# CIN recommendation tower on one core: the last group of layer 1 as three F32R products

## What was changed

Group 6, the last of layer 1, is from quad 5 on also the sum of three F32R products. ScalarE makes its high part at slot 6 of the quad and puts it where the high part of group 0 lay; VectorE makes its low part at slot 8; TensorE uses both at slot 11, as before. The low parts of the factors now lie over the factors themselves and are made in two places, for groups 0 and 1 and for group 6.

```diff
--- before.py
+++ after.py
@@ -52,7 +52,11 @@
 HALF_PARTS = (0, 2, 4, 7)
 
 
-SPLIT_FROM, SPLIT_GROUPS = 5, PAIRS[0][1]
+SPLIT_FROM, SPLIT_PAIRS = 5, (PAIRS[0], PAIRS[3])
+SPLIT_PLACE = {g: k for k, g in enumerate(g for first, end in SPLIT_PAIRS for g in range(first, end))}
+SPLIT_GROUPS = len(SPLIT_PLACE)
+
+K0_LOWS_AT = {(4 * SPLIT_FROM - 6, 9): 0, (4 * SPLIT_FROM - 4, 1): 1}
 
 
 NA = [5] * BLOCKS
@@ -105,7 +109,7 @@
 
 
 FRONT = {"first": (-17,), "pair": (-14, -1, 2, 5), "layer1": (1, 3, 5, 7, 8, 10, 11), "scalars": (17,),
-         "ec": (17,), "x1_high": (12,), "x1_low": (13,), "z1": (14,), "rows_high": (-9,), "rows_low": (-6,)}
+         "ec": (17,), "x1_high": (12,), "x1_low": (13,), "z1": (14,), "rows_high": (-9, 6), "rows_low": (-6, 8)}
 FRONT_OF_2 = {"first": (1,), "pair": (3, 6, 9, 11), "layer1": (9, 11, 13, 15, 17, 19, 20), "scalars": (4,),
               "ec": (5,), "x1_high": (21,), "x1_low": (22,), "z1": (23,)}
 FRONT_OF_3 = {"first": (-8,), "pair": (-6, -2, 2, 6), "layer1": (1, 3, 5, 7, 8, 10, 11), "scalars": (-3,),
@@ -198,10 +202,11 @@
         rotated_odd, rotated_late = shared("rotated1", [P, GROUPS + 1, QC])
         rotated = [rotated_even, rotated_odd]
         rows_low = [late_low, rotated_late]
-        rows_high = sb("rows_high", [GP, SPLIT_GROUPS, QC], F32R)
-        k0s = sb("k0s", [GP, GROUPS, P])
+
+        rows_high = sb("rows_high", [GP, max(end - first for first, end in SPLIT_PAIRS), QC], F32R)
+
+        k0s, k0l = shared("k0s", [GP, GROUPS, P])
         k0h = sb("k0h", [GP, SPLIT_GROUPS, P], F32R)
-        k0l = sb("k0l", [GP, SPLIT_GROUPS, P], F32R)
         x1h = [sb(f"x1h{i}", [P, QC], F32R) for i in range(2)]
         x1l = [sb(f"x1l{i}", [P, QC], F32R) for i in range(2)]
         ec = [sb(f"ec{i}", [P, JB, M]) for i in range(4)]
@@ -557,16 +562,20 @@
                     grams = grams_before(place("layer1", 0, v))
                     if grams:
                         pe.wait_ge(upper_out, grams)
-                if n >= SPLIT_FROM and g < SPLIT_GROUPS:
-                    pe.wait_ge(k0l_ready, 1)
-                    pe.wait_ge(rows_low_ready, n - SPLIT_FROM + 1)
-                    nc.tensor.matmul(x1_ps[:], k0h[:, g, :], rows_high[:, g, :], start=(g == 0), stop=False)
-                    nc.tensor.matmul(x1_ps[:], k0l[:, g, :], rows_high[:, g, :], start=False, stop=False)
-                    nc.tensor.matmul(x1_ps[:], k0h[:, g, :], rows_low[n % 2][0:GP, g, :], start=False, stop=False)\
+                start, stop = g == 0, g == GROUPS - 1
+                if n >= SPLIT_FROM and g in SPLIT_PLACE:
+                    k = SPLIT_PLACE[g]
+                    i = 0 if g < SPLIT_PAIRS[0][1] else 1
+                    pe.wait_ge(k0l_ready, i + 1)
+                    pe.wait_ge(rows_low_ready, len(SPLIT_PAIRS) * (n - SPLIT_FROM) + i + 1)
+                    high = rows_high[:, g - SPLIT_PAIRS[i][0], :]
+                    nc.tensor.matmul(x1_ps[:], k0h[:, k, :], high, start=start, stop=False)
+                    nc.tensor.matmul(x1_ps[:], k0l[:, g, :], high, start=False, stop=False)
+                    nc.tensor.matmul(x1_ps[:], k0h[:, k, :], rows_low[n % 2][0:GP, g, :], start=False, stop=stop)\
                         .then_inc(l1_step, 1)
                     return
                 nc.tensor.matmul(x1_ps[:, at:at + cols], k0s[:, g, :], rotated[n % 2][0:GP, g, at:at + cols],
-                                 start=(g == 0), stop=(g == GROUPS - 1)).then_inc(l1_step, 1)
+                                 start=start, stop=stop).then_inc(l1_step, 1)
 
             def layer2(kind, b, c, met=set()):
                 n, j, v = b // JB, b % JB, UNIT_OF_BLOCK[b]
@@ -714,11 +723,13 @@
                     act.wait_ge(ec_ready, 1 + sum(place("ec", 0, w) < here for w in range(1, len(UNITS))))
                 nc.scalar.copy(f_ps[0:GP, 0:cols], rotated[n % 2][0:GP, FIRST, at:at + cols]).then_inc(first_copied, 1)
 
-            def take_rows(v):
-                n, at, cols = UNITS[v]
-                act.wait_ge(pair_ready, len(PAIRS) * v + 1)
-                act.wait_ge(l1_step, GROUPS * (v - 1) + SPLIT_GROUPS)
-                nc.scalar.copy(rows_high[:], rotated[n % 2][0:GP, 0:SPLIT_GROUPS, :]).then_inc(rows_high_ready, 1)
+            def take_rows(v, i):
+                n, at, cols = UNITS[v]
+                first, end = SPLIT_PAIRS[i]
+                act.wait_ge(pair_ready, len(PAIRS) * v + PAIRS.index(SPLIT_PAIRS[i]) + 1)
+
+                act.wait_ge(l1_step, GROUPS * v + (SPLIT_PAIRS[0][1] if i else 0))
+                nc.scalar.copy(rows_high[:, 0:end - first, :], rotated[n % 2][0:GP, first:end, :]).then_inc(rows_high_ready, 1)
 
             def take_scalars(v):
                 n, at, cols = UNITS[v]
@@ -825,10 +836,12 @@
                         elif name == "x1_high":
                             take_x1(v)
                         elif name == "rows_high":
-                            take_rows(v)
+                            take_rows(v, i)
                     if (b, u) == (4, 0):
                         act.wait_ge(k0_ready, 1)
-                        nc.scalar.copy(k0h[:], k0s[:, 0:SPLIT_GROUPS, :]).then_inc(k0h_ready, 1)
+                        for first, end in SPLIT_PAIRS:
+                            last = nc.scalar.copy(k0h[:, SPLIT_PLACE[first]:SPLIT_PLACE[end - 1] + 1, :], k0s[:, first:end, :])
+                        last.then_inc(k0h_ready, 1)
                     if (b, u) in HIGHS_AT:
                         split(HIGHS_AT[b, u])
             def take_layer(done):
@@ -883,11 +896,13 @@
                 nc.vector.tensor_tensor(x1l[n % 2][:, at:at + cols], x1_ps[:, at:at + cols],
                                         x1h[n % 2][:, at:at + cols].bitcast(F32), ALU.subtract).then_inc(x1l_ready, 1)
 
-            def take_rows(v):
-                n, at, cols = UNITS[v]
-                dve.wait_ge(rows_high_ready, n - SPLIT_FROM + 1)
-                nc.vector.tensor_tensor(rows_low[n % 2][0:GP, 0:SPLIT_GROUPS, :], rotated[n % 2][0:GP, 0:SPLIT_GROUPS, :],
-                                        rows_high[:].bitcast(F32), ALU.subtract).then_inc(rows_low_ready, 1)
+            def take_rows(v, i):
+                n, at, cols = UNITS[v]
+                first, end = SPLIT_PAIRS[i]
+                dve.wait_ge(rows_high_ready, len(SPLIT_PAIRS) * (n - SPLIT_FROM) + i + 1)
+                nc.vector.tensor_tensor(rows_low[n % 2][0:GP, first:end, :], rotated[n % 2][0:GP, first:end, :],
+                                        rows_high[:, 0:end - first, :].bitcast(F32),
+                                        ALU.subtract).then_inc(rows_low_ready, 1)
 
             def take_z1(v):
                 n, at, cols = UNITS[v]
@@ -971,11 +986,14 @@
                         elif name == "z1":
                             take_z1(v)
                         elif name == "rows_low":
-                            take_rows(v)
-                    if (b, u) == (4, 4):
+                            take_rows(v, i)
+                    if (b, u) in K0_LOWS_AT:
+                        first, end = SPLIT_PAIRS[K0_LOWS_AT[b, u]]
                         dve.wait_ge(k0h_ready, 1)
-                        nc.vector.tensor_tensor(k0l[:], k0s[:, 0:SPLIT_GROUPS, :], k0h[:].bitcast(F32), ALU.subtract)\
-                            .then_inc(k0l_ready, 1)
+                        dve.wait_ge(l1_step, GROUPS * (SPLIT_FROM + 1))
+                        rows = slice(SPLIT_PLACE[first], SPLIT_PLACE[end - 1] + 1)
+                        nc.vector.tensor_tensor(k0l[:, first:end, :], k0s[:, first:end, :], k0h[:, rows, :].bitcast(F32),
+                                                ALU.subtract).then_inc(k0l_ready, 1)
                     if (b, u) in LOWS_AT:
                         split(LOWS_AT[b, u])
             merge(BLOCKS - 1)
```

## The program it belongs to

```python
x = x0                                   # e: 1024 x 40 x 16, gathered from 40 tables
for k in (k0, k1, k2):                   # k0: 128x40x40, k1: 128x128x40, k2: 128x128x40
    x = jnp.einsum('bhd,bmd,ohm->bod', x, x0, k)
    outputs.append(jnp.sum(x, axis=-1))
...
h = jnp.concatenate([z, dense_ctx], axis=1)
h = jnp.maximum(h @ W_top1 + b_top1, 0.0)
h = jnp.maximum(h @ W_top2 + b_top2, 0.0)
y = h @ W_top3
```

## Where the time went without the edit

| what | value |
|---|---|
| median of 3 runs (lowest, highest) | 1268.14 us (1267.74, 1268.6) |
| the profiled execution: time, span | 1268.26 us, 1266.5 us |
| TensorE (PE) busy, share of the span | 1233.1 us, 97% |
| VectorE (DVE) busy | 1051.1 us, 83% |
| GpSimd (POOL) busy | 994.6 us, 79% |
| ScalarE (ACT) busy | 884.7 us, 70% |
| chain that ended last | PE 87%, POOL 4%, DVE 4% |
| granted TensorE clock | 9 or more tenths in all 40 slices |

### One profiled run, no edit

One profiled execution on the slowest core, in us unless ns is written; L12 is line 12 of the kernel. 1 busy time (PEld: TensorE's weight loads), 2 busy tenths in 40 slices (PEclk: granted clock), 3 DMA queues, 4 the chain that ended last, 5 costly groups with the idle time before them and its releaser, 6 DMA issues.

```text
span 1266.5 us, 20890 instructions
## 1 busy us (share of the span) xinstructions
PE 1233.1 (97%) x5536; PEld 947.1 (75%) x5536; DVE 1051.1 (83%) x2970; ACT 884.7 (70%) x2837; POOL 994.6 (79%) x843
## 2 busy tenths in 40 slices
PE   2999999999999999999999999999999999999999
PEld 1776777777778777777777777777778877787777
DVE  4898899898875989989984898999896689878973
ACT  4665777777755777777873778777774777758872
POOL 7878898888975889988884898888886688856640
PEclk9999999999999999999999999999999999999999
DMA  6423632233330333332222332222333023332000
GB/s 175 101 63 85 154 68 59 68 73 72 72 72 3 72 72 72 72 72 68 53 51 47 71 68 56 48 60 63 70 72 72 15 63 68 72 70 55 4 1 1
DMA packets 130303, 81.37 MB, mean 64 GB/s; under 512 B 91255, under 2 KB 98935, under 8 KB 130056
## 3 DMA queue, kind: packets, MB, share of 16 engines
q1 hardware_dynamic: 119794, 77.27, 25.6%
q0 software_dynamic: 10240, 2.64, 2.8%
q10 hardware_dynamic: 150, 0.12, 0.0%
HBM read 73.42 MB, written 3.94 MB: 61 GB/s over the span
## 4 chain that ended last, share of the span: by engine, by line
PE 87%; POOL 4%; DVE 4%; issue 2%; DMA 2%; ACT 1%; SPq 0%; POOLq 0%; DVEq 0%; ACTq 0%
PE y_dve L589 11%; PE y_act L589 10%; PE y_dve L590 10%; PE y_dve L591 10%; PE y_act L590 10%; PE y_act L591 10%; PE x_ps L568 10%; PE g_ps L633 6%; DVE partial L916 2%; POOL partial L519 2%; POOL e L479 2%; PE g_ps L619 2%; PE f_ps L619 1%; DVE x L928 1%; PE x_ps L564 1%
## 5 line engine op out<-in xcount | busy, mean ns | idle before, releaser
L750 ACT ACTIVATE scaled<-y_act,ec 128x128 f32<-128x128 f32 x2556 | 725.7, 386 | 312.0 <-PE y_act L591 311.3
L916 DVE SCALAR_TENSOR_TENSOR partial<-y_dve,ec,partial 128x128 f32<-128x128 f32 x2544 | 696.4, 341 | 169.2 <-PE y_dve L591 128.6
L519 POOL TENSOR_TENSOR partial<-partial,scaled 128x512 f32<-128x512 f32 x383 | 517.5, 1351 | 85.0 <-ACT scaled L750 57.4
L479 POOL DMA_INDIRECT e<-in_table,ids_all x320 | 306.2, 957 | 58.1 <-issue 24.1
L589 PE MATMUL y_dve<-k1h,x1h 128*128 128x512 f32 x641 | 295.9, 462 | 3.0 <-DVE partial L916 1.8
L589 PE MATMUL y_act<-k1h,x1h 128*128 128x512 f32 x639 | 281.8, 441 | 1.8 <-issue 1.2
L590 PE MATMUL y_dve<-k1l,x1h 128*128 128x512 f32 x641 | 250.7, 391 | 0.0
L591 PE MATMUL y_dve<-k1h,x1l 128*128 128x512 f32 x641 | 250.0, 390 | 0.0
L590 PE MATMUL y_act<-k1l,x1h 128*128 128x512 f32 x639 | 249.8, 391 | 0.0
L591 PE MATMUL y_act<-k1h,x1l 128*128 128x512 f32 x639 | 249.1, 390 | 0.0
L519 POOL TENSOR_TENSOR partial<-scaled 128x512 f32<-128x512 f32 x128 | 166.9, 1304 | 82.4 <-ACT scaled L750 74.5
(11 more groups left out here) (142 smaller groups left out, 779.4 us busy)
## 6 DMA issues: line engine op xcount, KB each, us to landing
rotated<-e_rows SPq DMA_DIRECT2D x93, 560.0 KB
rotated<-e_rows SPq DMA_DIRECT2D x93, 80.0 KB
e<-in_table,ids_all POOLq DMA_INDIRECT x320, 6.2
ebd<-ec SPq DMA_DIRECT2D x256, 10.0 KB
G<-in_k_t SPq DMA_DIRECT2D x5, 512.0 KB, 5.6
k<-in_k_t SPq DMA_DIRECT2D x1, 2560.0 KB, 16.3
e_rows<-e SPq DMA_DIRECT2D x31, 80.0 KB, 2.4
e_rows<-e SPq DMA_DIRECT2D x31, 40.0 KB, 2.9
```

Of the source, the lines that this page charges most:

```text
L479: pool.indirect_dma_start(e[n % 3][:, g * D:(g + 1) * D], None, table, bass.IndirectOffsetOnAxis(ap=ids_all[:, n, g:g + 1], axis=0))\
L519: nc.gpsimd.tensor_tensor(into, first, scaled[:, i % RING, :], ALU.add).then_inc(sum_step, 1)
L750: ins = nc.scalar.activation(scaled[:, i % RING, k * P:(k + 1) * P], y_act[i % YA][:, k * P:(k + 1) * P], ACT.Copy, scale=ec[n % 4][:, j, ...
L916: nc.vector.scalar_tensor_tensor(out=into, in0=y_dve[i % YD][:, k * P:(k + 1) * P], scalar=ec[n % 4][:, j, m:m + 1], in1=into if c else su ...
```

## A guess before measuring

TensorE, busy for 97% of the span and 87% of the chain, was taken to bound the kernel. 4.4 us saved, with 1.5 to 2 us given back in waits, made some 2.7 us faster: 1265.4 us, between 1263.2 and 1269.0 us.

## On the chip

About level: a run takes 0.28% more time than it did.

The changed kernel takes 1272.17 us (median of 8 runs, 1271.36 to 1275.38), the kernel before, in the same rounds, 1268.16 us. The ratio is 1.0028, with a 95% interval of 1.0018 to 1.0038: 0.28% slower, and outside the range that was given.

A forecast was written before the change was run, and what follows sets the result against it.

The forecast's parts named there:

- TensorE bounds the kernel, and three F32R products cost 0.16 us less than one F32 product: Group 6 of layer 1 on TensorE, quads 5 to 31: 27 x 0.16 us = 4.4 us less, if nothing waits.
- The low part would be ready at 637.3, just ahead of 637.41, when TensorE wants it: VectorE's slot 8 chunk ends about 636.5, the low part follows at 637.3, so TensorE need not wait at group 6.
- z1 would end 0.4 us later, and the gram matmuls would wait 0.1 us: After 0.45 us of VectorE idle time, z1 ends at 642.7; gram matmuls come at 642.58, so wait about 0.1 us.
- half of a 1.64 us subtraction: VectorE's added subtraction of 512 columns at slot 8 was put at about 0.82 us.
- the wait per quad: TensorE waits about 0.1 us in most quads; 1.5 to 2 us of the saving is given back.
- no wait is left with layer 3: Where layer 3 stretches the slots, said to be one quad in four, TensorE has no wait left.
- ScalarE would absorb its copy: ScalarE's copy at slot 6 waits for the last product of rows; busy for only 70%, ScalarE should absorb it.
- The strongest other way: VectorE later: TensorE waits 6 to 8 us at group 6 or gram matmuls; chance of over 0.2% slower: 0.11.

## Review

### Why the prediction was wrong

The prediction said 1265.4 us, 0.2% faster; the kernel took 1272.17 us, 0.28% slower. The main cause is VectorE's new subtraction, 0.67 us in each of 27 quads, in a row of work whose end TensorE has to await: with it alone left out the same TensorE work took 1265.23 us, 0.40% faster than the kernel before, and with it left in, but group 6 again one F32 product, the time was that of the change (ratio 1.0029 against 1.0028). As long as VectorE's row sets the pace, the saving on TensorE is worth nothing.

- **TensorE bounds the kernel, and three F32R products cost 0.16 us less than one F32 product.** The size was right: 0.70 against 0.86 us in the chain, 27 x 0.165 = 4.4 us (the 0.16 that stood in the sum makes 4.3). Without the subtraction the kernel was 4.0 to 4.4 us faster than the one before, so this shows in full or nearly so, and neither the three products nor the new place of the low factors in memory, which that kernel keeps, costs time. That TensorE bounds the kernel was right only to within some tenths of a microsecond a quad: busy for 97% of the span, it met VectorE's work at the gram matmuls with nothing to spare before the change, and at group 6 as well after it.
- **The low part would be ready at 637.3, just ahead of 637.41, when TensorE wants it.** This failed. The two numbers come from two views of the profile. The chain gives a matmul's start some 0.13 to 0.16 us later than the timeline does (the gram matmul at 642.74 and at 642.61), and VectorE's ends came from the timeline. And the step from VectorE's end to TensorE's start was taken as nothing: it is 0.14 us (in the timeline the subtraction, 638.62 and 0.67 us long, ends at 639.29):

```profile
639.43 0.47 PE L572 MATMUL x_ps<-rows_high,k0h 120*128 120x512 f32 x1
```

With both, there was no room at all, and in ordinary quads TensorE lost 0.08 to 0.19 us at group 6, 0.14 us on average. Nothing had been put down for it.
- **z1 would end 0.4 us later, and the gram matmuls would wait 0.1 us.** This is the step that failed most. The shift was too large: half of a 1.64 us subtraction was taken, 0.82 us, and it took 0.67, of which 0.45 us went into idle time, and z1's end moved by only some 0.11 us with each ordinary quad. But the room that was set against it, 0.38 us from z1's end at 642.36 to the matmuls at 642.74, was not there. The first gram matmul in the timeline before the change, and after it:

```profile
642.61 0.37 PE L619 MATMUL f_ps<-ebd,x 64*128 64x164 f32 x1
644.84 0.37 PE L628 MATMUL f_ps<-ebd,x 64*128 64x164 f32 x1
```

From z1's end it is 0.25 us in both (642.36 and 644.59), and so in nearly every quad of either kernel. The kernel before had no slack there; it even lost some 0.07 us a quad to z1, for with z1 one chunk earlier the products behind the gram matmuls came that much sooner after those ahead of them. So VectorE's end set the start of the gram matmuls in both kernels: they waited 0.14 us longer than before, and what TensorE had gained ahead of them was lost. Moving z1 one chunk ahead, with everything else as changed, brought 1266.32 us, 0.21% faster than the kernel before.
- **The term that was mis-sized is the wait per quad**: 0.1 us was forecast, and 0.27 us was measured (0.14 on average at group 6 and 0.13 to 0.14 at the gram matmuls), against 0.165 saved. That is 0.1 us lost in an ordinary quad, 1.9 us in the 18 of them. Of the rest of the difference in the two traces (4.1 us in all), 1.5 us lie in the other nine quads (0.4 to 0.6 us lost in each of quads 5, 19 and 28, some 0.25 in each of 29 and 31, 0.1 to 0.2 gained in each of the four with layer 3). Why quads 5, 19, 28, 29 and 31 lost more was not tested. That no wait is left with layer 3 was right, but it comes in four of the 27 quads and not in one of four. The last part is 0.66 us that had arisen before the first split product of group 6. For the 0.66 us no cause was looked for, and such shifts at the start differ from profile to profile (0.6 us early to 2.4 us late in the others).
- **ScalarE would absorb its copy.** Right, and by more than it seemed. Its idle time for VectorE rose to 88.5 us in the change, the most striking new line of the waits. With that hold kept and the subtraction left out the kernel took 1265.23 us, and with most of the hold gone too, 1264.58 us; against their runs of before the two ratios (0.9960 and 0.9963) are not distinct.
- **The strongest other way, TensorE waiting 0.3 to 0.4 us in 20 quads, about 1271 us,** named the right mechanism; the waits were 0.27 us together in an ordinary quad. It was given too small a chance: the margins it hung on (0.1 and 0.16 us) were no larger than the error of reading them (0.13 to 0.16 us between the two views, and 0.14 to 0.25 us of handing over).

The hold could not simply be removed, either. With the copy one slot later the kernel took 1277.32 us: in quads 5 and 28 the subtraction then ran into one of GpSimd's additions and took 2.1 to 2.3 us, TensorE stood still for 1.85 to 2.06 us, and its granted clock fell (mean 0.66 over the next 5 us). The Trainium skill, page "SBUF — State Buffer", section "SBUF: two separate sides", says that a VectorE instruction with two SBUF inputs and a GpSimd instruction that reads SBUF lock each other out for a whole instruction, and that the one that starts first goes through. The trace agrees with the first part: in quad 5 the subtraction, 0.67 us by itself, ended 0.56 us after the addition had, 2.28 us after its own start, and in quad 19 of the change it was the addition that took 1.82 us. It does not bear out the second, as far as GpSimd's recorded starts, which are rough, can be trusted: in quad 28 the subtraction started 0.29 us ahead of the addition in the change and 0.28 us ahead with the copy at slot 7, but the first time it took 0.68 us and the addition 1.53, and the second time it took 2.11 us and the addition 1.27. So for quad 5 the trace shows why the slot of the copy mattered: in the change the addition was held for ScalarE's chunk by 0.39 us and began behind the subtraction, and with the copy later it was not held. For quad 28 the cause of the other outcome stays open. No run changed GpSimd's timing alone.

### What to carry to other kernels

Where an engine at 97% meets another engine's result once per round, measure the slack there before counting a saving: from the end of the one to the start of the other, in one and the same view, less the time of the handing over, which stays even when there is no slack. If the slack is near zero, work on the waiting engine is worthless to cut (here it could grow by as much again at almost no cost), and the first thing to move is the awaited result ahead of work that nobody awaits. A long idle time of a third engine, however striking, has to be tested before it is blamed.

### What the runs showed of the hardware

- A VectorE subtraction with two SBUF inputs, 120x512 F32, took 0.67 us while GpSimd was in a gather. Where it overlapped one of GpSimd's additions (1.28 us alone), one of the two grew: the addition to 1.53 and 1.82 us, or the subtraction to 1.24 us (quad 29) and to 2.1 to 2.3 us. For 120x1024 it took 1.28 us at best and 1.64 us in the median, so half of the median overstates the half-sized one.
- After 1.85 us without work TensorE's first products still came at their usual pace (0.23 to 0.24 us for the second to fourth), and 1.5 us behind the wait seven in a row ran at 0.43 us in place of 0.23 us, with a mean granted clock of 0.66 over 5 us. TensorE was 3.4 us later for it. With z1 one chunk earlier as well, a wait of 1.83 us in the same quad left the granted clock at 1.00, and TensorE was 1.8 us later. The Trainium skill, page "TensorE: Matmul & The Clock Gate", section "What's actually happening", has the same two levels, 1.2 and 2.4 GHz; the trace agrees, with products of 0.43 and 0.23 us.
- From the end of a VectorE instruction to the start of the TensorE instruction that awaits it: 0.14 us at a product, 0.15 us in the long wait (203.31 to 203.46), and 0.25 us at the gram matmuls, behind the transposes. Why it is longer there was not tested.
